# Ranking experts by raw logits, with the softmax and the sum of x placed elsewhere

**Profile.** One profiled execution on the slowest core, in us unless ns is written; L12 is line 12 of the kernel. 1 busy time (PEld: TensorE's weight loads), 2 busy tenths in 40 slices (PEclk: granted clock), 3 DMA queues, 4 the chain that ended last, 5 costly groups with the idle time before them and its releaser, 6 DMA issues.

```text
span 162.6 us, 4089 instructions
## 1 busy us (share of the span) xinstructions
PE 143.5 (88%) x1642; PEld 107.2 (66%) x1642; DVE 85.4 (53%) x228; ACT 91.3 (56%) x204; POOL 81.3 (50%) x83
## 2 busy tenths in 40 slices
PE   7899969878899899898897899899998999999940
PEld 3547755544456486775464448799998999999820
DVE  2540968663034247552335697867645655537450
ACT  3023799547736279558466737458655665566510
POOL 3920007937374018954752134889994555345300
PEclk9999999997799999999999999999999999999995
DMA  5999600399838800848103910000000000000001
GB/s 146 251 272 354 283 4 0 76 303 437 305 133 303 376 4 0 316 187 253 70 4 102 433 59 4 0 4 0 4 0 8 4 0 4 0 4 0 4 2 54
DMA packets 5959, 19.36 MB, mean 119 GB/s; under 512 B 465, under 2 KB 1841, under 8 KB 5426
## 3 DMA queue, kind: packets, MB, share of 16 engines
q1 hardware_dynamic: 5938, 19.08, 34.0%
HBM read 18.88 MB, written 0.20 MB: 117 GB/s over the span
## 4 chain that ended last, share of the span: by engine, by line
PE 64%; DVE 18%; ACT 7%; DMA 3%; issue 3%; POOL 3%; DVEq 0%; POOLq 0%; ACTq 0%
PE PS L1022 12%; PE PS L776 8%; PE PS L1068 8%; PE PS L1029 6%; PE PS L769 3%; PE PS L770 3%; ACT early L406 3%; PE PS L919 3%; DMA staged<-in_gateup 3%; PE PS L845 3%; PE PS L904 3%; PE PS L990 2%; DVE shared L577 2%; PE PS L907 2%; PE PS L763 2%
## 5 line engine op out<-in xcount | busy, mean ns | idle before, releaser
L293 POOL TENSOR_TENSOR wgu_sb<-staged,wgu_sb 128x432 f16<-128x432 f32 (+6 forms) x21 | 35.2, 1697 | 24.4 <-ACT wgu_sb L339 15.7
L776 PE MATMUL PS<-neg 128*128 128x512 f16 x125 | 31.4, 391 | 1.2 <-POOL neg L269 1.0
L301 POOL TENSOR_TENSOR wdh<-wd_sb,wdh 120x384 f16<-120x384 f32 (+11 forms) x26 | 21.6, 844 | 15.8 <-ACT wdh L440 12.8
L688 DVE TENSOR_TENSOR sel<-PS,sel 122x256 f16<-122x256 f32 (+13 forms) x33 | 13.2, 399 | 19.5 <-ACT sel L451 19.5
L776 PEld LDWEIGHTS PS<-neg 128*128 128x128 f16 x125 | 12.1, 101 | 13.4 <-issue 1.9
L1022 PE MATMUL PS<-early,wgu_sb 128*120 128x128 f16 (+6 forms) x282 | 20.5, 222 | 0.0
L1068 PE MATMUL PS<-wdh,sel 122*128 122x192 f16 (+7 forms) x180 | 18.8, 245 | 0.8 <-DVE sel L688 0.7
L440 ACT CAST wdh<-wd_sb 120x384 f16<-120x384 f32 (+11 forms) x26 | 12.4, 480 | 11.6 <-PE PS L1068 11.6
L1022 PEld LDWEIGHTS PS<-early,wgu_sb 128*120 128x120 f16 (+6 forms) x282 | 17.9, 128 | 1.2
L339 ACT CAST wgu_sb<-staged 128x432 f16<-128x432 f32 (+6 forms) x21 | 17.3, 873 | 2.2 <-DMA staged<-in_gateup 2.2
L406 ACT ACTIVATE early<-PS 128x512 f32<-128x512 f32 (+1 forms) x24 | 12.3, 543 | 7.9 <-PE PS L907 7.9
(11 more groups left out here) (166 smaller groups left out, 257.6 us busy)
## 6 DMA issues: line engine op xcount, KB each, us to landing
staged<-in_gateup SPq DMA_DIRECT2D x1, 1980.0 KB, 7.7
wd_sb<-in_down SPq DMA_DIRECT2D x1, 1920.0 KB, 12.2
staged<-in_gateup SPq DMA_DIRECT2D x1, 1633.5 KB, 6.8
wd_sb<-in_down SPq DMA_DIRECT2D x1, 1536.0 KB, 10.4
staged<-in_gateup SPq DMA_DIRECT2D x1, 1344.0 KB, 6.8
staged<-in_gateup SPq DMA_DIRECT2D x1, 1281.0 KB, 6.1
shared<-in_down SPq DMA_DIRECT2D x1, 1248.0 KB, 7.8
staged<-in_gateup SPq DMA_DIRECT2D x1, 1134.0 KB, 5.7
```

Source lines behind the costliest of these rows:

```text
L293: g.tensor_tensor(wgateup[e][1][:, m, c0:c1], staged_piece(p)[:, m, :], wgateup[e][0][:, m, c0:c1], ALU.subtract).then_inc(sem("lower"), 1)
L301: g.tensor_tensor(wd_half[1][0:w, u % NDOWN, 0:nc_, :], wdown[e][:, j:j + nc_, :], wd_half[0][0:w, u % NDOWN, 0:nc_, :], ALU.subtract).the ...
L688: v.tensor_tensor(lower, PS[0:CW[e], UP_BANKS[u % 3], 0:nc_ * P], upper, ALU.subtract).then_inc(sem("hid_lower"), 1)
L776: mm(PS[:, bank, :], neg1[:], neg1[:].unsqueeze(1).broadcast_to([P, 4, P]), start=True, stop=True)
```

**Old kernel.**

- median of 3 runs: 163.53 us (162.86 to 164.08)
- the profiled execution: 164.4 us, span 162.6 us
- busy share of TensorE, VectorE, ScalarE, GpSimd: 88%, 53%, 56%, 50%
- chain that ended last: TensorE 64%, VectorE 18%, ScalarE 7%
- VectorE reads the first logits: 90.13 us
- position products of TensorE (L969): 93.15 us
- first selections (L680): 94.06 us, 16 of them in 2.69 us
- gather (L990): 94.94 us, 16 products in 3.61 us
- first product silu times up (L721): 100.16 us
- granted TensorE clock, 85 to 108 us: 1.00

**Reference program.**

```python
t = _to_tokens(x)                      # 256 tokens x 192
t = t + attention(layernorm(t))
z = layernorm(t)
# feed-forward, with its residual on z
logits = z @ router_W.T                # 256 x 8
gate = softmax(logits)
val, idx = top_k(gate, 2)
out = 0
for e in range(8):                     # hidden sizes 432 ... 1584
    w = sum(where(idx == e, val, 0))
    out += w * ((silu(z @ gates[e].T) * (z @ ups[e].T)) @ downs[e].T)
t = t + (z + out)
```

**Change tried.** The ranking compares the raw logits, copied out of PSUM, and no longer the finished gates; the sum of the two comparison terms is folded into one reduction. The subtraction of the maximum comes after the selection flags. The exponential stays on ScalarE, but its sum, reciprocal, product and the masked gates (`gates`) come between VectorE's copies of the first and the second gathered half. The list lengths come between the two groups of selections and not in the third unit. ScalarE's fp16 copies of x are put ahead of the exponential. The sum of x and its normalised form stands ahead of the ranking, with a semaphore of its own. A wait is added to the second pass.

```diff
--- before.py
+++ after.py
@@ -421,14 +421,13 @@
                     upper(p, m)
             act.wait_ge(sem("L2_xT_ps"), 1)
             a.copy(xT[0:HALF, :, :], PS[0:HALF, 2, :].rearrange("p (c n) -> p c n", c=2)).then_inc(sem("L2_xT"), 1)
-            act.wait_ge(sem("logit_shift"), 1)
-            a.activation(rg[:, 1], rg[:, 0], ACT.Exp).then_inc(sem("logit_exp"), 1)
-
-            a.preload_act_table_set("silu_and_others")
             act.wait_ge(sem("L2_xn"), TC)
             for c0, at in ((0, 0), (P, 2 * P), (P, 2 * P + 2 * REST)):
                 n = P if c0 == 0 else REST
                 a.copy(zz[:, :, at:at + n], xn[:, :, c0:c0 + n]).then_inc(sem("zh"), 1)
+            act.wait_ge(sem("logit_shift"), 1)
+            a.activation(rg[:, 1], rg[:, 0], ACT.Exp).then_inc(sem("logit_exp"), 1)
+            a.preload_act_table_set("silu_and_others")
 
             def down_upper(u):
 
@@ -640,41 +639,46 @@
             def router():
                 dve.wait_ge(sem("logits_ps"), 1)
                 lg = PS[:, 3, 0:TC * EXPERTS].rearrange("p (t e) -> p t e", t=TC)
-                link(v.tensor_reduce(rs[:, 0, :], lg, AX.X, ALU.max))
-                v.tensor_tensor(rg[:, 0], lg, rs[:, 0, :].unsqueeze(2).broadcast_to([P, TC, EXPERTS]),
+                link(v.tensor_copy(rg[:, 2], lg))
+                other = rg[:, 2].unsqueeze(2).broadcast_to([P, TC, EXPERTS, EXPERTS])
+                own = rg[:, 2].unsqueeze(3).broadcast_to([P, TC, EXPERTS, EXPERTS])
+                rank, equal = rA[:, 0:2], rA[:, 2]
+                v.tensor_tensor(rank[:, 0], other, own, ALU.is_gt)
+                link(v.tensor_tensor(equal, other, own, ALU.is_equal))
+                lt = cst[:, C_LT:C_LT + EXPERTS * EXPERTS].unsqueeze(1).broadcast_to([P, TC, EXPERTS * EXPERTS])
+                link(v.tensor_tensor(rank[:, 1].rearrange("p t e j -> p t (e j)"), equal.rearrange("p t e j -> p t (e j)"), lt, ALU.mult))
+                link(v.tensor_reduce(rg[:, 3], rank[:].rearrange("p r t e j -> p (t e) r j"), AX.XY, ALU.add))
+                v.tensor_scalar(chosen[:], rg[:, 3], 2.0, None, ALU.is_lt).then_inc(sem("chosen"), 1)
+                v.tensor_scalar(absent[:], rg[:, 3], 2.0, FAR, ALU.is_ge, ALU.mult)
+                link(v.tensor_reduce(rs[:, 0, :], rg[:, 2], AX.X, ALU.max))
+                v.tensor_tensor(rg[:, 0], rg[:, 2], rs[:, 0, :].unsqueeze(2).broadcast_to([P, TC, EXPERTS]),
                                 ALU.subtract).then_inc(sem("logit_shift"), 1)
+
+                dve.wait_ge(sem("spot_ps"), 1)
+                link(v.scalar_tensor_tensor(spot[:, 0].rearrange("p t e -> p (t e)"), PS[:, 3, 32:32 + TC * EXPERTS], 1 / NEG,
+                                            absent[:].rearrange("p t e -> p (t e)"), ALU.mult, ALU.add))
+
+            def list_lengths():
+
+                link(v.tensor_reduce(most[:], PS[:, 6, 0:EXPERTS], AX.X, ALU.min))
+                v.tensor_scalar(spot[:, 1], spot[:, 0], -float(P), None, ALU.add).then_inc(sem("beyond"), 1)
+                v.tensor_scalar(more[:], most[:], (P + 0.5) * NEG, None, ALU.is_lt).then_inc(sem("more"), 1)
+
+            def gates():
+
                 dve.wait_ge(sem("logit_exp"), 1)
                 link(v.tensor_reduce(rs[:, 1, :], rg[:, 1], AX.X, ALU.add))
                 link(v.reciprocal(rs[:, 2, :], rs[:, 1, :]))
                 link(v.tensor_tensor(rg[:, 2], rg[:, 1], rs[:, 2, :].unsqueeze(2).broadcast_to([P, TC, EXPERTS]), ALU.mult))
-
-                other = rg[:, 2].unsqueeze(2).broadcast_to([P, TC, EXPERTS, EXPERTS])
-                own = rg[:, 2].unsqueeze(3).broadcast_to([P, TC, EXPERTS, EXPERTS])
-                v.tensor_tensor(rA[:, 0], other, own, ALU.is_gt)
-                link(v.tensor_tensor(rA[:, 1], other, own, ALU.is_equal))
-                lt = cst[:, C_LT:C_LT + EXPERTS * EXPERTS].unsqueeze(1).broadcast_to([P, TC, EXPERTS * EXPERTS])
-                link(v.tensor_tensor(rA[:, 2].rearrange("p t e j -> p t (e j)"), rA[:, 1].rearrange("p t e j -> p t (e j)"), lt, ALU.mult))
-                link(v.tensor_tensor(rA[:, 1], rA[:, 0], rA[:, 2], ALU.add))
-                link(v.tensor_reduce(rg[:, 3], rA[:, 1], AX.X, ALU.add))
-                v.tensor_scalar(chosen[:], rg[:, 3], 2.0, None, ALU.is_lt).then_inc(sem("chosen"), 1)
-                v.tensor_scalar(absent[:], rg[:, 3], 2.0, FAR, ALU.is_ge, ALU.mult)
                 link(v.scalar_tensor_tensor(wtop[:], rg[:, 3], 2.0, rg[:, 2], ALU.is_lt, ALU.mult))
-
-                dve.wait_ge(sem("spot_ps"), 1)
-                v.tensor_reduce(most[:], PS[:, 6, 0:EXPERTS], AX.X, ALU.min)
-                link(v.scalar_tensor_tensor(spot[:, 0].rearrange("p t e -> p (t e)"), PS[:, 3, 32:32 + TC * EXPERTS], 1 / NEG,
-                                            absent[:].rearrange("p t e -> p (t e)"), ALU.mult, ALU.add))
-
-            def list_lengths():
-
-                link(v.tensor_scalar(spot[:, 1], spot[:, 0], -float(P), None, ALU.add))
-                v.tensor_scalar(more[:], most[:], (P + 0.5) * NEG, None, ALU.is_lt).then_inc(sem("more"), 1)
-                link(v.tensor_tensor(acc[:], xs[:], xn[:], ALU.add))
 
             def expert_pass(n):
                 if n:
                     dve.wait_ge(sem("scatter"), EXPERTS)
+                    dve.wait_ge(sem("beyond"), 1)
                 for g in range(2):
+                    if n == 0 and g == 1:
+                        list_lengths()
                     for t in range(TC):
                         for e in range(g * 4, g * 4 + 4):
                             ins = v.tensor_scalar(pick[:, t, e, :], iotah[:], spot[:, n, t, e:e + 1], None, ALU.is_equal)
@@ -707,6 +711,8 @@
                         v.tensor_copy(zTe[:, z, 1, g * 4:(g + 1) * 4, :],
                                       PS[:, GATHER_BANKS[g][2 * z + 1], :].rearrange("p (e s) -> p e s", e=4)
                                       ).then_inc(sem("zTe_second"), 1)
+                    if n == 0 and g == 0:
+                        gates()
                 if n == 0:
                     link(v.tensor_copy(whalf[:, 0], wtop[:]))
                     v.tensor_tensor(whalf[:, 1], wtop[:], whalf[:, 0], ALU.subtract).then_inc(sem("weights_split"), 1)
@@ -723,14 +729,13 @@
                                     ).then_inc(sem("hid"), 1)
                     if j == 2 and e >= 1:
                         result(e - 1)
-                    if i == 2:
-                        list_lengths()
                 if n == 0:
                     hid_lower(len(UNITS) - 1)
                 result(EXPERTS - 1)
                 if n == 1:
                     dve.wait_ge(sem("out_done"), 16 * TC)
                 dve.wait_ge(sem("scatter"), (n + 1) * EXPERTS)
+                dve.wait_ge(sem("acc_set"), 1)
                 for t in range(TC):
                     v.tensor_tensor(acc[:, t, :], acc[:, t, :], PS[:, 6, t * DIM:(t + 1) * DIM], ALU.add
                                     ).then_inc(sem("acc_done"), 1)
@@ -743,6 +748,8 @@
             layer_norm(xs, 1)
             attention(1)
             layer_norm(xs, 2)
+            dve.wait_ge(sem("L2_xn"), TC)
+            v.tensor_tensor(acc[:], xs[:], xn[:], ALU.add).then_inc(sem("acc_set"), 1)
             router()
             expert_pass(0)
             dve.wait_ge(sem("more"), 1)
```

**Effect.** New time over old: 0.9912, so faster.

The kernel after takes 161.89 us (median of 20 runs, 160.81 to 163.21) against 163.56 us for the kernel before in the same comparison (20 runs, 162.56 to 165.16). The ratio is 0.9912, with a 95% interval of 0.9891 to 0.9933: about 1.4 us faster. The span of the profiled execution falls from 162.6 to 160.8 us. TensorE is busy for 143.1 us (143.5 before), VectorE for 83.7 (85.4), ScalarE for 91.4 (91.3), GpSimd for 81.5 (81.3): the work is nearly the same, its order is not.

The account below looks back on a forecast made before the run. The prediction took TensorE as nearly always occupied, partly with dummy products, so the release of real work counts. Its terms, 0.3 + 0.9, made about 1.3 us with a little more early start: 162.2 us, range 161.2 to 163.3.

Parts of the forecast that it names:

- The ranking shortens the way to the flags by 1.2 us: Routing on VectorE: ranking raw logits leaves five instructions instead of ten, so flags start near 91.7 us, 1.2 us sooner.
- The dummy products limit the gain at the start of the gather to 0.6 us: TensorE before the gather: the seven dummies, ending at 94.96 us before, end near 94.3; the gather starts 0.6 us sooner.
- The late gates and the list lengths eat half of the early start: VectorE pays 0.6 us for list lengths, 0.8 for gates; first silu product stays near 100.2 us; 0.3 of 0.6 kept.
- The 0.3 us of the sum: Start of the expert pass: the part of the gather's 0.6 us kept, as TensorE must wait for the first product.
- Taking the list lengths and the sum out of the third unit brings 0.9 us: Third unit: the lower half starts at about 104.5 us less the shift, not 105.39; 0.9 us more gained.
- The shift carries to the end: After the third unit: the loop is TensorE's with short waits, so the shift should carry to the end.

**Why the prediction was right, and where its steps were off.**

The forecast was 162.2 us, about 1.3 us saved in two steps, 0.3 at the start of the expert pass and 0.9 in its third unit. Measured were 161.89 us, a ratio of 0.9912 (0.9891 to 0.9933), and 1.71 us between the two traces from the normalisation of x to the final sum. The range held, and the size of the gain was forecast too small: the gain at the start of the expert pass was 0.83 us and not 0.3.

Some terms for what follows. Times "after the normalisation" are counted from VectorE's normalisation of x ahead of the routing. The gather is the group of TensorE products that collect each expert's tokens, with one-hot selections that VectorE makes; dummy products are TensorE work that keeps it busy while it would wait. The expert pass runs as 33 units, and TensorE's gate and up products of a unit wait for VectorE's lower half of the hidden values three units earlier, so the sixth unit waits for the third.

The main cause is that two delays which TensorE met one after the other are both gone, each worth about 0.9 us. First, selection flags come 1.03 us sooner from the raw logits, the gather behind them 0.98 us and the first down products 0.83 us sooner. Second, the list lengths and the sum of x no longer stand in front of the third unit's lower half, for which TensorE waited 1.0 us; that brings 0.88 us. With only the list lengths and the sum moved, the kernel's ratio to the one before was 0.996 (0.993 to 0.9989), and its final sum came 0.90 us sooner; with only the ranking, the late gates and the early casts changed, the ratio was 0.9922 (0.9894 to 0.9949) and the final sum 0.91 us sooner. The whole brought 1.71. The equal halves are those of the traces, one execution each; the intervals of the timed ratios are too wide to show how the gain is split.

- **The ranking shortens the way to the flags by 1.2 us: right in kind, 0.2 too much.** It was 1.03 us. One comparison took 0.52 us instead of 0.29, beside a GpSimd operation that the early casts had brought there; with the casts put back it took 0.28 us and the flags came 0.24 us sooner.
- **The dummy products limit the gain at the start of the gather to 0.6 us: wrong, it was 0.98 us.** The step read the end of the seven dummies before (94.96 us) as what released the gather at 94.94. With four dummies in place of seven in the kernel before, the gather started at 7.94 us after the normalisation just the same, and the trace named the selections; weight loading had stood idle for 0.45 us ahead of the gather, which could have been read beforehand. So the gain had to be counted from the first selections, and these come 1.22 us sooner, more than the flags: an instruction between the two (`absent`) took 0.66 us beside a GpSimd operation before and 0.17 us after. In the kernel after the dummies do seem to hold the gather, by an estimated 0.24 us (1.12 us from the first selection to the gather, 0.88 before), which no run there tests. So the step had what holds the gather wrong for the kernel before, and with it the size of the gain.
- **The late gates and the list lengths eat half of the early start: their size was right, the consequence too large.** The four gate instructions take 1.00 us between the copies (97.03 to 98.03 us), 0.8 in the forecast. The list lengths among the selections cost 0.34 us and not 0.6: the sixteen selections last 3.03 us (92.88 to 95.91) instead of 2.69. The two errors nearly cancel. What the step left out is that VectorE had stood idle there before, 0.22 us ahead of the copies of the second half and 0.41 us ahead of the first product silu times up, for which ScalarE's silu came late. That slack took up part of the work. The copies of the second half end 0.15 us sooner after the normalisation, and not later as forecast, the first product comes 0.64 us sooner and not at its old time, and the first down products 0.83 us sooner. The 0.3 us of the sum should have been 0.83: this is the term that was mis-sized.
- **Taking the list lengths and the sum out of the third unit brings 0.9 us: right.** Between the first down stage and the sixth unit the gain grows by 0.88 us; with the moves alone it was 0.90 us.
- **The shift carries to the end: right.** It is 1.71 us at the sixth unit and 1.71 us at the final sum.

The third unit deserves a closer look, because none of its parts tells the cost by its own duration. A subtraction of 16 elements took 1.57 us beside GpSimd's work and the sum of x 0.78 us behind it, with a tiny comparison between them 2.49 us of VectorE until the lower half started (102.90 to 105.39). In the kernel after, VectorE is idle for 1.35 us there. With the subtraction alone put back, the end moved by less than 0.1 us; with the sum alone, by 0.41 us; with the list lengths and the sum both back, TensorE waited 1.07 us and the end came 0.80 us later.

The casts of x look like a side matter and are not. With them behind the exponential the kernel took 163.3 us, a ratio of 1.0009 (0.9981 to 1.0038): the exponential now comes late, a table load of 1.28 us follows it, and the gather starts 1.82 us later than in the kernel after and 0.84 us later than in the kernel before. It starts at 94.41 us, 0.10 us behind the end of GpSimd's lower halves of x, for which it waits by program. The page "ScalarE: Activation LUTs" of the Trainium skill, section "What ACT_TABLE_LOAD costs", gives about 1,283 ns for the load, which this trace bears out with 1.28 us, and a drain of about 1,380 ns besides; here the exponential ends at 91.05 us, the load runs from 91.07 to 92.35 and the next cast starts at 92.37, so no such drain shows, and the measurement decides.

What stays open is small: the two parts alone sum to 1.81 us in the traces and the whole gives 1.71. The first down stage comes at 14.98 us with the ranking alone and at 15.13 in the kernel after, which has the list lengths among the selections, and at 15.05 us with one of their three instructions taken out from there; that fits the missing 0.1 us, but no run isolates all three. No run has the early casts with the old ranking either, so what the casts would bring alone is not shown. In the kernel before GpSimd's lower halves ended at 94.04 us, just ahead of the first selections, and the gather waited for the selections. What the casts could have freed there is the instruction of 0.66 us that took 0.17 in the kernel after, an estimated 0.5 us at most.

**What to carry to other kernels.**

Decide from what is strictly needed: a choice by rank doesn't need the softmax, and what is not needed for it can follow while another engine works. When a decision is brought forward, look at what else hung on the old order, as the casts behind the exponential did here: with these left in place the early decision made the gather 0.84 us later. Before putting a wait down to the end of dummy work, look for idle time of the weight loading ahead of the real work (0.45 us here), and settle it by a run with fewer dummies. Before counting work that is put off at its full length, look for idle time of that engine behind it. Small work on an idle engine is free only up to the slack of that place: count that slack against the sum of all that stands there, with the time for which another engine blocks it.

**What the hardware showed.**

Two engines took turns in ways that the element counts don't tell. VectorE's subtraction of 16 fp32 elements in each of 128 partitions took 1.57 us in four traces (the kernel before, the same with four dummies, the ranking alone, and the subtraction put back alone), each time ending within 0.05 us of a GpSimd subtraction of 1.81 us that had begun 0.27 us earlier; away from GpSimd's work it took 0.17 us. VectorE's sum of two SBUF tensors of 384 elements per partition took 0.56 us alone and 1.96 us beside the same GpSimd operation, ending 0.43 us behind it. This is what the Trainium skill's page "SBUF — State Buffer", section "Who interferes with whom", states: VectorE shares a port pair with GpSimd for `tensor_scalar` in a two-port mode, and an operation with two SBUF inputs contends with a GpSimd instruction that reads SBUF; the one that issues later blocks until the earlier is through. The traces agree for both kinds. A subtraction with one input in PSUM and one in SBUF kept its 0.42 us beside GpSimd's work (the lower half at 103.73 us in the kernel after, with GpSimd's operations at 102.02 and 103.79 us running beside it).

I had not expected that the stages are so repeatable from the normalisation on: the gather started at 6.96 us in four kernels with the new ranking and early casts, each in an execution of its own, while the absolute start of that stretch moved by 1.4 us between executions.
